# A causal polynomial attention in rounds of equal width: ten rounds of 512 columns a head in place of sixteen steps of 512 to 128

**Trace summary.** How to read it: one execution, slowest core, us unless ns; L and a number is a source line. 1 busy time by engine, 2 the same in 40 slices (tenths; PEclk the granted TensorE clock), 3 DMA queues, 4 the chain that set the end, 5 groups by cost and what they waited for, 6 DMA issues and landing times. The chain is left out here.

```text
span 956.1 us, 18240 instructions
## 1 busy us (share of the span) xinstructions
PE 875.2 (92%) x6642; PEld 453.9 (47%) x6642; DVE 665.7 (70%) x997; ACT 643.6 (67%) x1408; POOL 380.5 (40%) x376
## 2 busy tenths in 40 slices
PE   4699999999999999989999897898689999999997
PEld 2333444443444444478888884322234344434443
DVE  7879988898888988233333388577867776766654
ACT  4568887888888888833333233576478877887775
POOL 4112141325444343026666431355727554745200
PEclk9579999999999999999999999799699999999999
DMA  7715634222322000157767540299987999999700
GB/s 229 265 40 217 234 114 176 103 107 94 112 97 111 25 30 25 52 150 219 218 202 220 164 144 21 68 149 148 121 87 75 104 113 103 102 104 111 81 12 23
DMA packets 81484, 114.03 MB, mean 119 GB/s; under 512 B 14482, under 2 KB 58516, under 8 KB 78964
## 3 DMA queue, kind: packets, MB, share of 16 engines
q1 hardware_dynamic: 74228, 94.62, 50.0%
q0 software_dynamic: 6352, 17.86, 5.5%
q10 hardware_dynamic: 816, 0.39, 0.1%
HBM read 56.00 MB, written 33.57 MB: 94 GB/s over the span
## 5 line engine op out<-in xcount | busy, mean ns | idle before, releaser
L1034 DVE TENSOR_REDUCE a_nmax<-quad 128x2 f32<-128x1024 f32 x256 | 301.6, 1214 | 44.0 <-PE quad L622 43.9
L812 ACT ACTIVATE a_probs<-bank 128x512 f32<-128x512 f32 x334 | 188.6, 604 | 27.4 <-PE bank L635 13.4
L1899 ACT ACTIVATE a_late<-quad 128x256 f32<-128x256 f32 (+3 forms) x512 | 180.6, 463 | 37.2 <-PE quad L1668 36.5
L652 PE MATMUL av<-a_probs,a_va 128*32 128x256 f32 x2048 | 164.4, 394 | 7.8 <-ACT a_osb L819 7.6
L2054 DVE SCALAR_TENSOR_TENSOR a_late<-a_late,const 128x512 f32<-128x512 f32 x128 | 117.8, 928 | 74.1 <-ACT a_late L1899 73.8
L635 PE MATMUL bank<-q_stack,k_stack 25*128 25x512 f32 x334 | 139.2, 503 | 0.7 <-DMA q_stack<-a_ntop 0.5
L622 PE MATMUL quad<-k_stack,q_stack 24*128 24x512 f32 x512 | 132.9, 520 | 4.7 <-DVE a_nmax L1034 2.8
L812 ACT ACTIVATE a_probs<-misc 128x512 f32<-128x512 f32 x178 | 107.6, 604 | 14.9 <-PE bank L635 11.0
L1668 PE MATMUL quad<-q_stack,k_stack 96*128 96x256 bf16 (+3 forms) x512 | 104.4, 305 | 7.4 <-ACT a_late L1899 3.7
L1679 PE MATMUL av<-a_late,a_va 128*32 128x512 f32 (+3 forms) x1024 | 96.1, 448 | 8.0 <-DVE a_late L2065 7.0
L1397 DVE TENSOR_TENSOR m_hid<-m_act,quad 128x512 f32<-128x512 f32 x55 | 37.5, 684 | 79.2 <-PE quad L1326 75.0
(11 more groups left out here) (317 smaller groups left out, 1386.0 us busy)
## 6 DMA issues: line engine op xcount, KB each, us to landing
spread<-a_parts SPq DMA_DIRECT2D x48, 256.0 KB, 3.2
q_stack<-a_parts SPq DMA_DIRECT2D x96, 128.0 KB, 7.3
k_stack<-a_parts SPq DMA_DIRECT2D x96, 128.0 KB, 7.7
wu<-packed_weights SPq DMA_DIRECT2D x20, 384.0 KB, 3.4
m_wu<-packed_weights SPq DMA_DIRECT2D x19, 384.0 KB, 3.5
q_stack<-spread SPq DMA_DIRECT2D x7, 1024.0 KB, 5.1
k_stack<-spread SPq DMA_DIRECT2D x7, 1024.0 KB, 8.7
sorted_rows<-in_shape_constants POOLq DMA_DIRECT2D x5, 1040.0 KB, 6.7
```

Of the source, the lines that this page charges most:

```text
L652: last = pe.matmul(av[STRIP * j:STRIP * (j + 1), at], va[b % 2][:, kt, GH * j + c, :], probs[:, (GH * s + j) % PROBS, at], start=(kt == 0 ...
L812: act.activation(probs[:, (GH * s + j) % PROBS, :], bank_of(n)[:, :], ACT.Exp, scale=scale).then_inc(unit_read, 1)
L1034: dve.tensor_reduce(nmax[quad % 2][:, at:at + 2 * TT:TT], max_pair(n), AX_X, ALU.max, negate=True).then_inc(max_free, 1)
L1899: act.activation(probs[:, (64 * b + n) % 12, kt * P:T], quad[:, n % 4, kt * P:T], ACT.Square, bias=1.0, scale=0.25)\
```

**Old kernel.**

| | value |
|---|---|
| median time of 3 runs | 959.31 us |
| profiled execution, and its span | 957.87 us, 956.1 us |
| TensorE busy over the span | 875.2 us (92%) |
| VectorE busy | 665.7 us (70%) |
| ScalarE busy | 643.6 us (67%) |
| GpSimd busy | 380.5 us (40%) |
| scores of this attention (L1668) | 104.4 us, 512 matmuls, from 676.9 to 943.9 us |
| squares (L1899) | 180.6 us, 512 activations |
| masks (L2054) | 117.8 us, 128 operations |
| weighing (L1679) | 96.1 us, 1024 matmul instructions |
| window 820 to 840 us: TensorE, VectorE, ScalarE busy | 19.42, 13.76, 15.78 of 20 us |

**Task.**

```python
# second layer's attention (8 images of 512 tokens, 128 channels, 16 heads, 16 features a head)
def taylor_exp(x):
    x2 = (x[..., :, None] * x[..., None, :]).reshape(*x.shape[:-1], d * d) / r2
    return jnp.concatenate([ones, x / rrd, x2 / rd], axis=-1)
...
q = (hidden_states @ Wq.T).reshape(b, l, NUM_HEADS, FEATURE_DIM).transpose(0, 2, 1, 3)
k = (hidden_states @ Wk.T).reshape(b, l, NUM_HEADS, FEATURE_DIM).transpose(0, 2, 1, 3)
v = (hidden_states @ Wv.T).reshape(b, l, NUM_HEADS, HEAD_DIM).transpose(0, 2, 1, 3)
qf = taylor_exp(q)
kf = taylor_exp(k)
A = jnp.einsum('bhnd,bhmd->bhnm', qf, kf)
A = jnp.tril(A)
y = jnp.einsum('bhnm,bhme->bhne', A, v)
z = 1.0 / (jnp.einsum('bhld,bhld->bhl', qf, jnp.cumsum(kf, axis=2)) + EPS)
y = y * z[..., None]
y = y.transpose(0, 2, 1, 3).reshape(b, l, NUM_HEADS * HEAD_DIM)
return y @ Wo.T
...
# the whole
xn = _layernorm(x, axis=-1)
x = x + _L0_attn_ref(xn, ...) * _silu(_L0_ffn_ref(xn, ...))   # softmax attention; mixture of experts
xn = _layernorm(x, axis=-1)
x = x + _L1_attn_ref(xn, ...) * _silu(_L1_ffn_ref(xn, ...))   # the attention above; a coupled net
```

**Patch.** Each round now has 512 columns a head. Of two groups (g, g+1), rounds 0 and 1 are the first key tiles (512 columns) of each; rounds 2 and 3 put the fourth key tile (128 columns, at 0) and the second (384 columns, at 128) of one group side by side in one bank; round 4 puts the third key tiles (256 columns each) of both groups side by side. An image has ten rounds, and 40 squares of 512 columns in place of 64 of 512 to 128. The mask of a round is one operation over 128 columns of four heads in rounds 0 and 1, and over 256 columns of four heads in rounds 2 to 4, with a second copy of the triangle beside the first. The matmuls of scores and weighing keep their sizes and number. The side work moves to new places between rounds (`QK_AT` and the lines behind it).

```diff
...
@@ -1538,6 +1539,23 @@
             else:
                 wait(engine, updated[n % 2], (n - B) // 2 + 1)
 
+        ROUNDS = 10
+        QK_AT, CAST_AT, GATHER_AT, TURN_AT, PROJECT_AT, VALUES_AT = (1, 4, 7, 9), (2, 5, 8, 9), (2, 3), 5, 6, 8
+
+        def pieces(u):
+
+            g, r = 2 * (u // 5), u % 5
+            if r < 2:
+                return ((g + r, 0, 0),)
+            if r < 4:
+                return ((g + r - 2, 3, 0), (g + r - 2, 1, P))
+            return ((g, 2, 0), (g + 1, 2, 2 * P))
+
+        def columns(piece):
+
+            g, kt, at = piece
+            return slice(at, at + T - kt * P)
+
         def by_pairs(a):
 
             return a.rearrange("p t (c two j) s -> p (t c) two j s", two=2, j=GH)
...
@@ -1655,30 +1673,33 @@
                                      start=True, stop=True)
                 last.then_inc(v_mm, 1)
 
-            def score(b, par, t, j):
-                g, kt = t // TT, t % TT
-                h, n = GH * g + j, 4 * t + j
-                if t == 0 and j == 0:
+            def score(b, par, u, j):
+                n = 4 * u + j
+                if u == 0 and j == 0:
                     wait(pe, stack_a, STACK * (b + 1))
-                if t == 8 and j == 0:
+                if u == ROUNDS // 2 and j == 0:
                     wait(pe, stack_b, STACK * (b + 1))
-                if b == 0 and t == 0:
+                if b == 0 and u == 0:
                     wait(pe, (lay[1], lay[2], lay[3], lay[3])[j], (ALL // 2, SLOTS, ALL - 1, ALL)[j])
-                wait(pe, squared, 64 * b + n - 3)
-                pe.matmul(quad[:, n % 4, kt * P:T], ks[par][:, h, kt * P:(kt + 1) * P], qs[par][:, h, kt * P:T],
-                          start=True, stop=True).then_inc(s_mm, 1)
-
-            def weigh(b, par, t):
-                g, kt = t // TT, t % TT
-                wait(pe, masked, 16 * b + t + 1)
-                if t % 8 == 0:
-                    wait(pe, o_read, 2 * b + t // 8)
-                if t == 0:
+                wait(pe, squared, 4 * ROUNDS * b + n - 3)
+                for piece in pieces(u):
+                    g, kt, at = piece
+                    last = pe.matmul(quad[:, n % 4, columns(piece)], ks[par][:, GH * g + j, kt * P:(kt + 1) * P],
+                                     qs[par][:, GH * g + j, kt * P:T], start=True, stop=True)
+                last.then_inc(s_mm, 1)
+
+            def weigh(b, par, u):
+                wait(pe, masked, ROUNDS * b + u + 1)
+                if u % 5 == 0:
+                    wait(pe, o_read, 2 * b + u // 5)
+                if u == 0:
                     wait(pe, v_read, 3 * b + 3)
-                for j in range(GH):
-                    last = pe.matmul(av[STRIP * j:STRIP * (j + 1), kt * P:T], va[par][:, kt, GH * g + j, :],
-                                     probs[:, (64 * b + 4 * t + j) % 12, kt * P:T], start=(t % 8 == 0), stop=(t % 8 == 7),
-                                     skip_group_check=True)
+                for piece in pieces(u):
+                    g, kt, at = piece
+                    for j in range(GH):
+                        last = pe.matmul(av[STRIP * j:STRIP * (j + 1), kt * P:T], va[par][:, kt, GH * g + j, :],
+                                         probs[:, (4 * ROUNDS * b + 4 * u + j) % 12, columns(piece)], start=(u % 5 == 0),
+                                         stop=(u % 5 == 4 and piece == pieces(u)[-1]), skip_group_check=True)
                 last.then_inc(av_mm, 1)
 
             def gather(b, par, pair):
...
@@ -1723,25 +1744,24 @@
                 last.then_inc(gate_mm, 1)
 
             def main(i, par, n):
-                for t in range(STEPS):
+                for u in range(ROUNDS):
                     for j in range(GH):
-                        score(i, par, t, j)
-                    if n == 0 and 3 <= t < 3 + B:
-                        turn_gate(t - 3)
-                    if t >= 2:
-                        weigh(i, par, t - 2)
+                        score(i, par, u, j)
+                    if n == 0 and u >= 2:
+                        turn_gate(u - 2)
+                    if u >= 2:
+                        weigh(i, par, u - 2)
                     elif n >= 1:
-                        weigh(i - 1, 1 - par, STEPS - 2 + t)
-                    if n <= 5 and t in (1, 2, 11, 12):
-                        q_k(i + 2, par, t - 1 if t < 8 else t - 9)
-
-                    if t in (4, 5) and n >= 1:
-                        gather(i - 1, 1 - par, t - 4)
-                    if t == 7 and n >= 1:
+                        weigh(i - 1, 1 - par, ROUNDS - 2 + u)
+                    if n <= 5 and u in QK_AT:
+                        q_k(i + 2, par, QK_AT.index(u))
+                    if u in GATHER_AT and n >= 1:
+                        gather(i - 1, 1 - par, GATHER_AT.index(u))
+                    if u == TURN_AT and n >= 1:
                         turn_y(i - 1)
-                    if t == 9 and n >= 1:
+                    if u == PROJECT_AT and n >= 1:
                         project(i - 1)
-                    if t == 10 and n <= 6:
+                    if u == VALUES_AT and n <= 6:
                         wait(pe, v_read, 3 * i + 3)
                         wait(pe, yt_read, i)
                         values(i + 1, 1 - par)
...
@@ -1860,16 +1880,16 @@
                 last.then_inc(yt_mm, 1)
 
             def project_last(pair):
-                wait(pe, squared, 64 * B)
+                wait(pe, squared, 4 * ROUNDS * B)
                 wait(pe, yt_read, B + pair)
                 for k in range(2):
                     t = 2 * pair + k
                     last = pe.matmul(quad[:, pair, k * P:(k + 1) * P], yT[:, t * P:(t + 1) * P], S["wo1T"], start=True, stop=True)
                 last.then_inc(pr_mm, 1)
 
+            weigh(B - 1, 1, ROUNDS - 2)
             wait(pe, o_read, 2 * B)
-            weigh(B - 1, 1, STEPS - 2)
-            weigh(B - 1, 1, STEPS - 1)
+            weigh(B - 1, 1, ROUNDS - 1)
             gather(B - 1, 1, 0)
             gather(B - 1, 1, 1)
             turn_last(0)
...
@@ -1886,21 +1906,20 @@
                 wait(act, split, 4 * b + k - 1)
                 act.activation(full[op][:, :], (S["misc"] if b < 2 else misc2)[:, :], ACT.Copy).then_inc(qk_read, 1)
 
-            def squares(b, t):
-                kt = t % TT
-                if b == 0 and t == 2:
+            def squares(b, u):
+                if b == 0 and u == 2:
                     wait(act, coupled, ALL)
                 for j in range(GH):
-                    n = 4 * t + j
+                    n = 4 * u + j
                     if j == 0:
 
-                        wait(act, av_mm, 16 * b + t - 2)
-                    wait(act, s_mm, 64 * b + n + 1)
-                    act.activation(probs[:, (64 * b + n) % 12, kt * P:T], quad[:, n % 4, kt * P:T], ACT.Square, bias=1.0, scale=0.25)\
+                        wait(act, av_mm, ROUNDS * b + u - 2)
+                    wait(act, s_mm, 4 * ROUNDS * b + n + 1)
+                    act.activation(probs[:, (4 * ROUNDS * b + n) % 12, :], quad[:, n % 4, :], ACT.Square, bias=1.0, scale=0.25)\
                        .then_inc(squared, 1)
 
             def read_o(b, par, half):
-                wait(act, av_mm, 16 * b + 8 * half + 8)
+                wait(act, av_mm, ROUNDS * b + 5 * half + 5)
                 wait(act, c_mm, 2 * (b - 1))
                 act.activation(osb[par][:, half, :], av[:, :], ACT.Copy).then_inc(o_read, 1)
...
@@ -1916,17 +1935,17 @@
                 act.activation(gate[t % 2], out[t // GROUP][:, t % GROUP, :], ACT.Silu).then_inc(gated, 1)
 
             def main(i, par, n):
-                for t in range(STEPS):
-                    squares(i, t)
-                    if n == 0 and 2 <= t < 2 + B:
-                        open_gate(t - 2)
-                    if t == 1 and n >= 1:
+                for u in range(ROUNDS):
+                    squares(i, u)
+                    if n == 0 and 1 <= u < 1 + B:
+                        open_gate(u - 1)
+                    if u == 1 and n >= 1:
                         read_o(i - 1, 1 - par, 1)
-                    if t == 9:
+                    if u == 6:
                         read_o(i, par, 0)
-                    if n <= 5 and t in (1, 2, 11, 12):
-                        read_qk(i + 2, t - 1 if t < 8 else t - 9)
-                    if t == 7 and n >= 1:
+                    if n <= 5 and u in QK_AT:
+                        read_qk(i + 2, QK_AT.index(u))
+                    if u == TURN_AT and n >= 1:
                         read_yT(i - 1)
 
             def store(c):
...
@@ -2045,19 +2064,23 @@
                 wait(dve, stack_b if half else stack_a, STACK * b)
                 dve.tensor_copy(parts[k][:, 0, :], full[op][:, :]).then_inc(qk_cast, 1)
 
-            def mask(b, t):
-
-                kt = t % TT
-                at = 4 * ((16 * b + t) % 3)
-                blocks = probs[:, at:at + 4, kt * P:(kt + 1) * P]
```

(50 more changed lines are left out.)

**Forecast.** The prediction took TensorE and ScalarE together to bound the second attention. From 32.9 to about 30.2 us an image, taken as 2.5 us less on eight images, gave 20 us, cut to 19 for the end images: 940 us, range 927 to 955.

**After the run.** New time over old: 0.9674, so faster.

The changed kernel took a median of 926.22 us (921.28 to 930.68, 10 runs) beside 958.04 us for the kernel before (10 runs): 31.8 us less, a ratio of 0.9674 with a 95% interval of 0.9635 to 0.9714. The time lies 0.8 us under the predicted range.

What follows compares the result with a forecast made beforehand.

Steps and rivals of the forecast that it cites:

- TensorE and ScalarE bound each other: Second attention before the change: TensorE runs only two steps ahead of the squares, ScalarE waits during side work; 32.9 us an image.
- ScalarE's fixed share goes: Second attention's squares: 40 in place of 64 remove 24 fixed shares of about 0.09 us, 2.2 us an image.
- The short steps go: 128-column squares: ScalarE idled 17.0 us ahead of them, 6.6 us ahead of 512-column ones; that waiting goes, no separate gain given.
- About 30.2 us an image: Second attention after the change, summed by rounds with side work on the longer engine; taken as 2.5 us less an image.
- The rival: Second attention: TensorE alone binds, and a 2.7 us mask delays weighing by 1 us an image: 967 us; chance of slower 0.06.

**Why the time fell, and by more than predicted.**

The forecast was 940 us, 19 us less; measured were 926.2 us, 31.8 us less. The direction was right, and so was the claim that TensorE and ScalarE bound each other in the kernel before. The size was wrong, and of the two reasons given for it one was false.

**The main cause.** In each of sixteen steps an image, TensorE makes the scores of four heads, ScalarE squares them, and two steps later TensorE weighs the values with them; the change makes ten rounds of equal width of them. An image went from 32.74 to 29.08 us, 3.66 us less. In the profiles the changed kernel gains 33.3 us from the first square to the end: 5.4 us in the first half image, up to the first copy of the weighed sums out of TensorE's bank, and 27.8 us in the seven and a half images behind it. Two thirds of the 3.66 us, 2.40 us, are waits of TensorE, most of them for squares, that rounds of equal width took away. One third, 1.26 us, is that TensorE changes fewer times between scores and weighings. The split comes from the changed kernel with TensorE's rounds cut back into sixteen runs of scores and sixteen weighings: it took 30.34 us an image and 936.3 us in all, with TensorE busy all of the time. Of the 2.40 us, 1.84 us are the length of the squares: with squares of 128 columns only (part of the computation left out), the kernel before fell to 30.90 us an image. The last 0.56 us are not isolated by a run. In the kernel before with short squares the chain shows a cast in front of a mask in VectorE's queue there, once an image; ten masks in place of sixteen, fewer handovers between the engines and the new places of the side work are in these 0.56 us as well. With the side work at its former relative places the changed kernel took 29.33 us an image, so there the places were worth 0.25 us.

**"ScalarE's fixed share goes": false.** The prediction priced 24 fewer squares at 0.09 us each, 2.2 us an image, nearly all of its gain. The changed kernel with the shared banks squared piece by piece, 64 squares again, kept all of its gain (928.1 us, 29.08 us an image) though ScalarE worked 1.5 us longer. The kernel before with 40 squares, two heads in one, gained nothing (956.7 us, ratio 0.9952 to 1.0034). The price of one instruction is in line with a page: the Trainium skill, ScalarE: Activation LUTs, section "What ACT_TABLE_LOAD costs", gives an activation with immediate operands 186 ns and 0.833 ns a column, of which about 93 ns overlap back to back, and the trace of before agrees with 0.83 ns and 0.09 us. Added to or taken from a whole image, 24 instructions were worth less, 1.5 us and 1.3 us of ScalarE's busy time in these two runs. But ScalarE was busy only 25.8 us of 32.7. What held TensorE was not ScalarE's sum but its uneven flow: a step of 512 columns had 2.06 us of squares against about 1.5 us of matmuls (0.97 us of scores and 0.57 us of weighing in the chain), a step of 128 columns 0.8 us of squares against a weighing of 384 columns and whatever side work lay there, and four banks hold only four heads of work in either case. Behind a wide step even narrow scores are slow: four of 256 columns took 1.43 us where the squares of 384 columns held them, and 0.60 us elsewhere.

**"The short steps go": right, and undersized.** It was written down as the second reason, without a figure of its own; beside the 2.2 us of the first, the sum left it 0.3 us. It is the first: in the kernel before the chain of waits gave 16.3% to squares, in the changed one none. Order does not do it. The sixteen steps in the new order, unshared, took 34.39 us an image and 965.9 us. It takes the sharing of a bank, so that each bank freed and filled is 512 columns of work.

**"About 30.2 us an image": the step that failed in the sum.** It added up, round by round, the longer of the two engines, with the side work on top. So it took 2.06 us of squares as the length of every round and laid TensorE's side work on them. Measured, a round goes by TensorE, 0.97 us of scores and 1.00 us of weighing, each from its start to the start of the next:

```profile
750.27 1.04 PE L1687 MATMUL quad<-q_stack,k_stack 96*128 96x256 bf16 x8
751.24 1.07 PE L1700 MATMUL av<-a_late,a_va 128*32 128x128 f32 x16
752.24 1.12 PE L1668 MATMUL bank<-xnT,w1T 128*128 128x512 f32 x2
```

By these lengths ScalarE falls behind by 0.09 us in a round, and it catches up while TensorE does side work, since TensorE is idle for only 0.03 us an image. Ten rounds of 1.97 us leave 9.4 us of side work in an image of 29.08 us; ten of 2.06 us with the same side work would be 30.0 us, an estimate, since the prediction doesn't show its terms. An image of 29.08 us holds 29.05 us of TensorE, and it falls to no less than 28.88 us when the squares are cut to a quarter. So after such a change the sum of TensorE alone was the right forecast. The subtraction behind it was off too: 32.9 less 30.2 is 2.7 us, and the prediction went on with 2.5 us. Measured were 3.66 us, 1.16 us more, and on eight images these are 9 us of the 12.8 us shortfall. The remainder is at the start: from the first square to the first copy of the weighed sums, half an image, it took 31.66 us before and 26.22 us after, 5.44 us less, where the sum had allowed less than 2 us. No run isolates that part. The cut into sixteen runs isn't it, since the changed kernel so cut took 26.7 us there; the length of the squares explains 2.1 us, since the kernel before with short squares took 29.6 us.

**The switches.** The prediction counted columns and matmuls, found both unchanged, and had no term for the number of switches between scores and weighings. Six more of each, with short squares and TensorE never idle in either kernel, took 1.46 us an image, 0.24 us for one there and back. By their starts, two weighings of 128 and 384 columns took 0.36 and 0.78 us where one of both took 1.00 us, and two half runs of scores 0.53 and 0.54 us where a whole one took 0.97 us: 0.14 and 0.10 us more. The Trainium skill, TensorEngine Tiling (Array Packing), section "Key Properties", says that changing the tiling mode drains the array. The weighings use four strips of 32 columns and the scores the whole width, so each weighing is such a change; the 0.24 us agree with a drain, though no run separates the mode from the data type, which changes too.

**The rival.** That the mask over 1,024 values would grow to 2.7 us and hold up the weighing by 1 us an image did not happen: it took 1.33 us on average, and TensorE was idle for 0.03 us an image. That TensorE alone would bind did come true, but after a gain and not in place of one. That placing the side work anew carried the gain did not hold either: at the former relative places the changed kernel took 926.8 us.

**What to carry to other kernels.**

When two engines pass work through a few buffers, look at how much work each buffer carries, not at the instruction count of the busier engine: narrow tiles occupy a whole buffer and starve the reader, wide ones starve the writer. Put narrow tiles side by side until every buffer is full, and forecast the result by the sum of the engine that then never idles. Among matmuls of different shapes, count the switches as well as the columns.

**What the runs showed of the hardware that was not expected.**

- A column-tiled f32 weighing after bf16 scores, and the return to scores, cost 0.24 us beside the columns (1.46 us for six an image with short squares, 1.26 us with full ones); two pieces in one weighing pay it once.
- A wait between two short matmuls hardly shows as idle time of TensorE: 0.90 us an image was idle in the kernel before, and 2.40 us went when the waits did.
- The square of two heads' banks in one instruction of 768 columns took as long as its columns ask (two in 1.56 us), and the kernel with such squares took as long as before (ratio 0.9993). Whether the later freeing of two banks cost what the fewer instructions gained, the run can't tell.
- The order of the same sixteen steps alone was worth 1.7 us an image, for the worse.
